# The second attention's row factor moved from the queries into the exp and the row maxima

### What does this kernel compute?

```python
x = x + tanh(g_xattn[0]) * L0_xattn(layernorm(x), ctx, mask, ...)
x = x + tanh(g_ffn[0])   * L0_ffn(layernorm(x), ...)        # fp8 round trip, 512x512
x = x + tanh(g_xattn[1]) * L1_xattn(layernorm(x), ctx, ...) # the second attention
x = x + tanh(g_ffn[1])   * L1_ffn(layernorm(x), ...)

def L1_xattn(hidden, ctx, wq, wk, wv, wo, ln_w):            # 32 heads of 16, 8 key heads
    x = rmsnorm(hidden, ln_w)                               # one factor per row (token)
    q = (x @ wq.T); k = (ctx @ wk.T); v = (ctx @ wv.T)
    scores = q k.T / sqrt(16)                               # 128 x 128 for each of 32 heads
    return softmax(scores) @ v @ wo.T
```

### What was edited?

The matmul that turns the factor, ScalarE's copy of it and the two waits for it are gone. VectorE copies the queries as they are. Each of the eight row maxima is followed by a wait for its own result and by a 128x4 multiplication with `rs[:, 2:3]` into the new `nms`, and the exps of the second attention take `nms` as bias and the factor as scale, both columns. The order of everything else is as it was.

```diff
-                if n == BANKS:
-                    pe.wait_ge(S["rsb"], 1)
...
-                    if rep == 0 and c == NCH - 1:
-                        pe.wait_ge(S["rs"], 3)
-                        mm(RSB[:, 0:P], rs[:, 2:3].to_broadcast([P, P]), ident, start=True, stop=True)\
-                            .then_inc(S["rsb_mm"], 1)
...
             def probs(n):
-                act.wait_ge(S["nmax"], n + 1)
+                if n < BANKS:
+                    act.wait_ge(S["nmax"], n + 1)
+                else:
+                    act.wait_ge(S["rs"], 3)
+                    act.wait_ge(S["nms"], n - BANKS + 1)
...
-                        last = act.activation(out, src, ACT.Exp, bias=nmax[:, n, h:h + 1],
+                        last = act.activation(out, src, ACT.Exp, bias=nms[:, n - BANKS, h:h + 1], scale=rs[:, 2:3],
                                               accum_out=psum_[:, n - BANKS, h:h + 1])
...
-            act.wait_ge(S["rsb_mm"], 1)
-            act.activation(rsb[:, :], RSB[:, 0:P], ACT.Copy).then_inc(S["rsb"], 1)
...
-                dve.tensor_tensor(q1[:, rep, :], QP1[rep % 2][:, 0:P], rsb[:, :], ALU.mult).then_inc(S["q1"], 1)
+                dve.tensor_copy(q1[:, rep, :], QP1[rep % 2][:, 0:P]).then_inc(S["q1"], 1)
+
+            def scaled_max(n):
+
+                row_max(BANKS + n)
+                dve.wait_ge(S["nmax"], BANKS + n + 1)
+                dve.wait_ge(S["rs"], 3)
+                dve.tensor_scalar(nms[:, n, :], nmax[:, BANKS + n, :], rs[:, 2:3], None, ALU.mult).then_inc(S["nms"], 1)
...
-            dve.wait_ge(S["rsb"], 1)
             queries1(0)
             queries1(1)
-            row_max(BANKS)
-            row_max(BANKS + 1)
+            scaled_max(0)
+            scaled_max(1)
```

More of the change, by code:

```diff
@@ L112, in flamingo_block @@
         q1 = sb("q1", [P, REP, P])
-        rsb = sb("rsb", [P, P]); k1b = sb("k1b", [P, BH, P]); v1 = sb("v1", [P, KV, SLOT])
+        nms = sb("nms", [P, BANKS, BH]); k1b = sb("k1b", [P, BH, P]); v1 = sb("v1", [P, KV, SLOT])
         o1 = sb("o1", [P, REP, P]); x3 = sb("x3", [P, DM])
@@ L130, in flamingo_block @@
         O0, O0T, ON0T = [O[:, 0:P], A[:, 0:P]], [O[:, P:2 * P], A[:, P:2 * P]], PT[0]
-        WQ1_MEAN, WLOW_MEAN, RSB = SC[3], PT[1], PT[0]
+        WQ1_MEAN, WLOW_MEAN = SC[3], PT[1]
         WO, LOWP, LS = SC[0], PT[0], SC[1]
@@ L140, in flamingo_block @@
                                           "wq1", "wo1", "wlow", "wup")}
-        S = {n: sem(n) for n in """warm_set zeroed wq1_mean wmean mud wlow_mean wlow_c rsb_mm rsb mrow bn mv ve rs gain inv fac lim bqs identb erow
+        S = {n: sem(n) for n in """warm_set zeroed wq1_mean wmean mud wlow_mean wlow_c mrow bn mv ve rs gain inv fac lim bqs identb erow
              xln0 k0_mm q0_mm k0 q0 v0_mm v0 kv1_mm v1 k1b ws wa wm wt wt_dve wu wu_dve wq8 wq1
-             scores nmax probs probs_half prec prec_half norm norm_half probt_mm probt_mm_half probt pv
+             scores nmax nms probs probs_half prec prec_half norm norm_half probt_mm probt_mm_half probt pv
              oraw oraw_dve o0t_mm rec0 on0 on0t_mm
@@ L819, in _ @@
                               ALU.subtract).then_inc(S["wlow_c"], 1)
-            dve.wait_ge(S["rsb"], 1)
             queries1(0)
             queries1(1)
-            row_max(BANKS)
-            row_max(BANKS + 1)
+            scaled_max(0)
+            scaled_max(1)
             queries1(2)
-            row_max(BANKS + 2)
+            scaled_max(2)
             sums(0)
             queries1(3)
-            row_max(BANKS + 3)
+            scaled_max(3)
             sums(1)
             for n in range(S_LEAD, BANKS, 2):
-                row_max(BANKS + n)
+                scaled_max(n)
                 sums(n - 2)
@@ L835, in _ @@
                 sums(n - 1)
-                row_max(BANKS + n + 1)
+                scaled_max(n + 1)
                 probt_copy(BANKS + n - 3)
```

### What did one profiled run look like?

The page is one execution under the profiler, slowest core; times in us unless marked ns, Lnnn a source line. Parts: engine busy times, 40 slices in busy tenths (PEclk is TensorE's granted clock), DMA queues, the critical chain, the costliest instruction groups (busy, mean ns, idle before and its releaser), DMA issues.

```text
span 71.0 us, 1316 instructions; the slowest of 8 cores (70.1 to 71.0 us)
## 1 busy us (share of the span) xinstructions
PE 61.4 (87%) x434; PEld 36.6 (52%) x436; DVE 48.5 (68%) x122; ACT 39.4 (55%) x143; POOL 26.7 (38%) x41
## 2 busy tenths in 40 slices
PE   5999997794989899999898999997998998989430
PEld 1333666553546466743562697784664454446310
DVE  0074989999796689968499925568898964093340
ACT  0710339999996919956194410999999610131300
POOL 6312012999989992040000300057948700003000
PEclk9999999999999999999999999999999999999999
DMA  0996989999997400000000000000000000000004
GB/s 5 278 97 120 192 345 424 423 162 170 177 270 313 159 5 5 0 0 0 9 0 0 0 0 0 0 0 0 9 0 0 0 0 0 0 0 0 0 4 144
DMA packets 2247, 5.87 MB, mean 83 GB/s; under 512 B 385, under 2 KB 833, under 8 KB 1986
## 3 DMA queue, kind: packets, MB, share of 16 engines
q1 hardware_dynamic: 1952, 5.65, 31.1%
q10 hardware_dynamic: 290, 0.15, 0.7%
HBM read 5.54 MB, written 0.26 MB: 82 GB/s over the span
## 4 chain that ended last, share of the span: by engine, by line
PE 46%; DVE 38%; issue 6%; POOL 3%; ACT 2%; DVEq 1%; ACTq 0%; POOLq 0%
PE SC L191 9%; PE SC L215 8%; DVE nmax L680 7%; DVE probt L691 6%; PE SC L338 6%; PE PT L234 4%; PE O L322 3%; PE O L279 2%; PE A L279 2%; DVE bn L615 2%; DVE k L631 2%; POOL rs L877 2%; PE PT L471 2%; PE A L322 2%; POOL prob L882 1%
## 5 line engine op out<-in xcount | busy, mean ns | idle before, releaser
L493 ACT ACTIVATE prob<-SC,nmax 128x128 f32<-128x128 f32 x32 | 11.4, 461 | 2.8 <-DVE nmax L680 2.8
L680 DVE TENSOR_REDUCE nmax<-SC 128x4 f32<-128x512 f32 x16 | 10.7, 682 | 2.5 <-PE SC L215 2.4
L877 POOL TENSOR_TENSOR rs<-ve,halfm 128x1 f32<-128x1 f32 x4 | 2.5, 622 | 20.9 <-DVE ve L619 20.9
L491 ACT ACTIVATE prob<-SC,nmax 128x128 f32<-128x128 f32 x32 | 9.2, 403 | 2.0 <-DVE nmax L680 2.0
L882 POOL TENSOR_TENSOR prob<-prob,prec 128x512 f32<-128x512 f32 x7 | 7.2, 1041 | 7.9 <-DVE prec L685 7.9
L691 DVE COPY probt<-PT 128x512 f32<-128x512 f32 x14 | 9.5, 679 | 0.9 <-PE PT L234 0.6
L234 PE MATMUL PT<-w,prob 128*128 128x128 f32 x56 | 9.1, 285 | 0.9 <-POOL prob L882 0.4
L493 ACT ACTIVATION_READ_ACCUMULATOR prob<-SC,nmax 128x1 f32 x32 | 9.3, 301 | 0.0
L234 PEld LDWEIGHTS PT<-w,prob 128*128 128x128 f32 x56 | 5.9, 140 | 4.9 <-issue 2.2
L191 PE MATMUL SC<-warm_src 128*128 128x512 bf16 x18 | 6.9, 548 | 0.9 <-POOL warm_src L919 0.9
L279 PE MATMUL O<-probt,v 128*32 128x128 f32 x64 | 3.4, 284 | 1.7 <-DVE probt L691 0.9
(11 more groups left out here) (170 smaller groups left out, 114.0 us busy)
## 6 DMA issues: line engine op xcount, KB each, us to landing
wf<-in_wf SPq DMA_DIRECT2D x2, 512.0 KB, 9.1
wq<-in_wq SPq DMA_DIRECT2D x1, 1024.0 KB, 10.8
wo<-in_wo SPq DMA_DIRECT2D x1, 1024.0 KB, 16.0
wkv<-in_wkv SPq DMA_DIRECT2D x1, 512.0 KB, 10.5
wlow<-in_wlow SPq DMA_DIRECT2D x1, 272.0 KB, 16.0
x<-in_x SPq DMA_DIRECT2D x1, 256.0 KB, 3.1
ctxn<-in_ctxn SPq DMA_DIRECT2D x1, 256.0 KB, 9.0
ctxt<-in_ctxt SPq DMA_DIRECT2D x1, 256.0 KB, 10.7
```

The costliest lines, as they stand in the source:

```text
L491: last = act.activation(out, src, ACT.Exp, bias=nmax[:, n, h:h + 1])
L493: last = act.activation(out, src, ACT.Exp, bias=nmax[:, n, h:h + 1], accum_out=psum_[:, n - BANKS, h:h + 1])
L680: dve.tensor_reduce(nmax[:, n, :], SC[n % S_BANKS][:, :].rearrange("p (h j) -> p h j", h=BH), AX_X, ALU.max, negate=True).then_inc(S["nmax ...
L877: pool.tensor_tensor(rs[:, n:n + 1], ve[:, n:n + 1], halfm[:, :], ALU.pow).then_inc(S["rs"], 1)
```

### What were the times without the change?

| what | value |
|---|---|
| time, median of 3 runs | 72.84 us (72.3 to 72.87) |
| the profiled execution's own time | 72.75 us |
| its span on the slowest core | 71.0 us |
| TensorE busy | 61.4 us, 87% |
| VectorE busy | 48.5 us, 68% |
| ScalarE busy | 39.4 us, 55% |
| second attention's exps (L493) | 32, first starts at 44.48 us, 11.4 us busy |
| first attention's exps (L491), bias a column, no sum | 32, 403 ns each |
| four copies to `k1b` (L566), scale a column | 359 to 377 ns each, 1.14 us for the four |
| granted TensorE clock, mean of each core | 0.986 to 1.000 |

### Faster or slower?

The kernel now needs 5.4% more time.

The changed kernel took 76.66 us (median, 76.39 to 76.74) against 72.77 us for the kernel before: ratio 1.0538, 95% interval 1.0509 to 1.0567, 3.9 us slower. The profiled execution took 76.74 us, and its slowest core had a span of 74.9 us. Some executions of any kernel take some per cent longer, with cores at a lower clock; they are left out of the ratios.

A forecast was written before the change was run, and what follows sets the result against it. TensorE was to set the pace at the second attention's start, then nearly full VectorE, feeding a TensorE busy to the end. About 0.36 us for two scalings, less a little early gain, gave +0.25 us: 73.1 us, range 72.4 to 73.9.

The forecast's parts named there:

- the turn of the factor lay on the way to the first exp: Start of second attention: without the turn on TensorE, query products and scores move ahead by about 0.35 us.
- Both terms: At the first exp: scores about 0.35 us earlier without the turn, less 0.18 us of VectorE for the first scaling.
- I estimate 0.18 us more of VectorE for each bank: Row maxima of the second attention: each scaling waits for its maximum and adds 0.18 us, 1.4 us in all.
- I expect no more for having both: ScalarE's 32 exps, nearly back to back in 11.4 us: bias and scale columns together add no time.
- The way to a slower kernel that was named: Second column adds about 0.035 us per exp step; ScalarE becomes last wait, 1.1 us later, time near 74.0 us.
- An outcome over 1% slower: Whole kernel: slower by over 1% was given 0.23, within 1% 0.68, faster by over 1% 0.09.
- The sum of the rest, scalings against turn: Two scalings on the nearly full VectorE add about 0.36 us; a little early gain remains, sum about +0.25 us.

### Why was the prediction wrong?

The forecast was 73.1 us with a range of 72.4 to 73.9; the change took the kernel from 72.77 to 76.66 us.

**The main cause is the second column operand of the exp.** The second attention does 32 exps of 128x128 back to back on ScalarE. With a bias column they start 0.345 us apart, with a bias and a scale column 0.44 us apart; 32 times 0.092 is 2.9 us. A column of ones as scale, added to the kernel before and nothing else, made it 3.9% slower (2.8 us), of which about 0.25 us lies outside the spans of its cores and is not the column's. With the column kept and the stretched scalings gone, the changed kernel still took 75.61 us.

**A second cause runs beside it: the form of the scaling.** A 128x4 multiplication on VectorE, from SBUF to SBUF and issued while GpSimd multiplies probabilities, did not finish until GpSimd did: 0.53 to 0.87 us where it otherwise lasts 0.23. The eight scalings alone, added to the kernel before, took 75.99 us, 3.4 us more and so no less than the column alone. With the scale column left out the changed kernel took 75.05 us; the same with another small operation in place of the scaling, which has one source in PSUM, took 72.64 us, the time of the kernel before. The Trainium skill, "SBUF — State Buffer", section "Who interferes with whom", says that a VectorE instruction in a two-port mode, which tensor_scalar can enter, and a GpSimd instruction lock each other out: whichever is issued first holds the shared ports for its whole length, while a VectorE instruction with at most one SBUF input outside those modes does not contend. By that rule, the traces agree: ends match within 0.03 us, and the form with a PSUM source took 0.16 us inside GpSimd's work. That the port is the mechanism is the page's; the runs show the dependence on form and on GpSimd's end. They do not tell whether the other instruction or the source in PSUM was what freed it.

**On top comes the clock.** On core 2 of the changed kernel TensorE waits between 54 and 58 us for copies of VectorE that come behind the exps and scalings (it is busy 1.04 of the last 2 us), then the granted clock falls to 1.2 GHz just before its dense last stretch, and two output products take 2.08 instead of 1.12 us. Filling the waits with products that compute nothing took the changed kernel to 75.34 us, 1.3 us less, and in its profiled execution no core lost the clock. The Trainium skill, "TensorE: Matmul & The Clock Gate", section "What's actually happening", says that the throttled state is the default and activity releases it; the trace agrees, as the clock fell after the sparse stretch and not in the filled kernel. Which cores lose it was not settled: core 3 had the same gaps as core 2 and kept its clock.

The spans of single cores tell the three apart (median us, from the executions that enter the ratios; a core has lost its clock where its mean is under 0.98; beside the last five kernels, the one before took 72.63 us):

| kernel | cores that kept the clock | cores that lost it | time |
|---|---|---|---|
| before | 70.5 | none | 72.77 |
| changed | 72.9 | 74.75 | 76.66 |
| changed, scalings with a source in PSUM | 72.75 | 73.85 | 75.61 |
| changed, no scale column | 72.0 | 73.05 | 75.05 |
| changed, both of these | 70.5 | none | 72.64 |
| before, plus a scale column | 73.0 | none | 75.5 |
| before, plus the scalings | 72.4 | 73.8 | 75.99 |

On cores that keep the clock the column makes up about 2.3 of the 2.4 us: with it in place the stretched scalings add 0.15 us, and without it they cost 1.5 (1.9 when added to the kernel before). The two hide behind each other, so their costs do not add, and taking away the column alone gave back only 1.6 us. Most of what the scalings add to the column, and the rest of the 3.9 us, shows on cores whose clock fell.

Point by point:

- That the turn of the factor lay on the way to the first exp, and that removing it and adding one scaling would bring that exp 0.15 to 0.2 us earlier, was right in direction; it came 0.26 us earlier, counted from the moment when the row's variance is ready. Both terms were too small, and their errors partly cancelled by luck: the scores came 0.57 us earlier where 0.35 was forecast, and the first scaling cost 0.31 us where 0.18 was.
- "I estimate 0.18 us more of VectorE for each bank" was somewhat low even for an unstretched scaling. In the kernel before, the instruction after a row maximum started 0.61 us after it; with the scaling between, the second maximum starts 0.86 us after the first, 0.25 more, and 0.81 with the form that has a source in PSUM. The step that failed is that a small operation has the same length everywhere. It was taken from one 128x1 row at 39.99 us, when GpSimd was idle (it began its work on the row factor at 40.23), and used for a stretch in which GpSimd was busy 5.5 of 8 us.
- "I expect no more for having both" columns is the step that failed by most. The argument compared an exp with a bias column with a copy with a scale column. They cost about the same because each has one column. What it needed was a row with none, and the trace of the kernel before had one (shortest, middle and longest duration in ns):

```profile
L593 ACT ACTIVATE rsb<-PT x1: 278/278/278, 41.4 to 41.4; 128x128 f32<-128x128 f32 x1
```
```profile
L566 ACT ACTIVATE k1b<-O,cst x4: 359/368/377, 29.4 to 30.1; 128x128 f32<-128x128 f32 x4
```

  The copy of the turned factor has the shape of the copies to `k1b` and comes from PSUM like them, but has no column. One column was thus worth 80 to 100 ns in the profile before, and a second one, times 32 on an engine with no idle time there, was 2.6 to 3.2 us. The Trainium skill, "ScalarE: Activation LUTs", section "What ACT_TABLE_LOAD costs", says that each [128,1] pointer operand adds about 93 ns to an ACTIVATE; the trace agrees with 92 ns per exp.
- The way to a slower kernel that was named, a longer exp step, was the right one. Its size, 0.035 us, came with no row named for it and measured 0.092, so that 1.1 us became 2.8. An outcome over 1% slower was given a chance of 0.23. That the clock could fall on some cores was not foreseen at all.
- The sum of the rest, scalings against turn, was forecast as +0.25 us. With the column left out and the scalings in the short form it measured 0.0 us (ratio 1.0004, interval 0.9984 to 1.0025).

### What carries over to other kernels?

Cost an operand, not an operation: compare rows of one shape with and without a column operand, and multiply by the count where the engine has no idle time. A small operation added to VectorE can take its length from what GpSimd is doing at that moment, so read GpSimd's row of the same window before you price it, and see whether a form with a source in PSUM frees it. When two suspects each cost most of the loss by themselves, take both away at once: the single removals (76.66 to 75.05 and to 75.61) told little until the double one gave 72.64. And compare cores that kept their clock with each other before you compare times.

### What did the runs show that was not expected?

- A VectorE multiplication of 128x4 lasted 0.87 us instead of 0.23: it ended with a GpSimd instruction that it shares no data with. Inversions of the same size, also from SBUF to SBUF, kept 0.17 to 0.18 us.
- Even unblocked, the 128x4 operation with one source in PSUM was shorter (0.16 us) than the one from SBUF to SBUF (0.23 us).
- Twelve products without a use made the changed kernel 1.3 us faster.
- Without the turn of the factor, eight cheap operations in VectorE's program and the waits for them cost nothing on balance: 72.64 against 72.63 us. That kernel leaves the factor out of scores and maxima, so it is no replacement for the one before.
